# Moving v's transposes, a convolution step, the output sums and parts of POOL's weight split within a delta-rule step, and halving the weight columns of three products

## The edit

TensorE transposes v ahead of the 128-token level and not behind the first solve. The output sums and the spread of the scales of head d come behind the inverse's second product of the same block size, on VectorE the sums likewise. The convolution step q2 comes behind the masks of level 16. POOL's split of the low weight part, one operation of 896 columns, becomes four: gate and keys stay in place, queries and values come behind the scaled masks; the gate projection waits for the first part alone. Level 64 and the two 64-token inverse products take 32 weight columns per product, with twice as many products.

```diff
@@ -211,7 +211,7 @@
                       "kq16", "kq32", "kq64", "kq128", "ev0", "ev1", "ev2", "ev4", "ev8", "ev16", "ev32",
                       "k64_ok", "t1_ok", "t2_ok", "t4_ok", "t8_ok", "t16_ok", "t32_ok", "s1_ok", "s2_ok", "s4_ok", "s8_ok", "s16_ok", "s32_ok", "r_ok", "og_raw", "st_ok",
                       "og_ok"],
-            "POOL": ["wh_lo", "g_sum", "os_ok", "kl2", "kl4", "kl8", "kl16", "kl32", "kl64", "kl128", "nh_ok",
+            "POOL": ["wf_lo", "wh_lo", "g_sum", "os_ok", "kl2", "kl4", "kl8", "kl16", "kl32", "kl64", "kl128", "nh_ok",
                      "mb0", "mb1", "mb2", "wo_ok", "rr_ok"],
         }
 
@@ -374,7 +374,7 @@
 
             def proj_g(u, p):
 
-                now(pe, u, "wh_lo")
+                now(pe, u, "wf_lo")
                 before(pe, u, "g_read")
                 older(pe, u, "v_norm")
                 three(bG, W_F, fh[:, :], fl[:, :], p, True, True).then_inc(S["proj_g"], 1)
@@ -383,6 +383,8 @@
 
                 bnk, w0 = {"k": (bX, W_K), "q": (bY, W_Q), "v": (bfirst_v if u.h == 0 else bX, W_V)}[n]
                 if t == 0:
+                    if n == "k":
+                        now(pe, u, "wh_lo")
                     if n == "v":
                         if u.h > 0:
                             now(pe, u, "cv3_k")
@@ -442,9 +444,10 @@
 
                 now(pe, u, "kq64", "kl64", "ev16")
                 for c in range(NC):
-                    rows = slice(c % 2 * H, (c % 2 + 1) * H)
-                    last = mm(bB[rows, c * P:(c + 1) * P].rearrange("p (k h) -> p k h", k=2),
-                              KL[:, c * P:c * P + 64], KQ[:, :, c * P + 64:(c + 1) * P], start=True, stop=True)
+                    for s in range(2):
+                        row = c % 2 * H + s * SB
+                        last = mm(bB[row:row + SB, c * P:(c + 1) * P].rearrange("p (k h) -> p k h", k=2),
+                                  KL[:, c * P + s * SB:c * P + (s + 1) * SB], KQ[:, :, c * P + 64:(c + 1) * P], start=True, stop=True)
                 last.then_inc(S["lv64_mm"], 1)
 
             def level128(u):
@@ -492,8 +495,9 @@
                 constant_wait(pe)
                 now(pe, u, "k64_ok", "t32_ok")
                 for c in range(NC):
-                    last = mm(bM[64:128, c * 64:(c + 1) * 64], LT64[p][0:64, c, :], Tm[0:64, c, :],
-                              start=True, stop=True)
+                    for s in range(2):
+                        last = mm(bM[H + s * SB:H + (s + 1) * SB, c * 64:(c + 1) * 64], LT64[p][0:64, c, s * SB:(s + 1) * SB],
+                                  Tm[0:64, c, :], start=True, stop=True)
                 last.then_inc(S["m64_mm"], 1)
 
             def inv_t64(u):
@@ -501,8 +505,9 @@
                 constant_wait(pe)
                 now(pe, u, "m64_ok", "s32_ok")
                 for c in range(NC):
-                    last = mm(bM[0:64, 256 + c * 64:256 + (c + 1) * 64], M64[64:128, c, :], Tt[64:128, c, :],
-                              start=True, stop=True)
+                    for s in range(2):
+                        last = mm(bM[s * SB:(s + 1) * SB, 256 + c * 64:256 + (c + 1) * 64], M64[64:128, c, s * SB:(s + 1) * SB],
+                                  Tt[64:128, c, :], start=True, stop=True)
                 last.then_inc(S["t64_mm"], 1)
 
             def solve_0(u, p):
@@ -584,16 +589,16 @@
                         dense(fill[h][0])
                         level_outputs(a.h, "before lv2")
                     level(a, h)
-                    if d and h == 2:
-                        out_norms(d)
                     if h > 2:
                         dense(fill[h][0])
-                    if d and h == 4:
-                        spread(d)
                     spare(a.h, h)
                     level_outputs(a.h, f"m{h}")
                     if b:
                         inv_t(b, h)
+                    if d and h == 2:
+                        out_norms(d)
+                    if d and h == 4:
+                        spread(d)
                     dense(fill[h][1])
                     level_outputs(a.h, f"t{h}")
                 if b:
@@ -602,12 +607,12 @@
                     level64(a)
                 if b:
                     inv_t64(b)
+                v_turn(a, b, c)
                 if a:
                     level128(a)
                 spare(a.h, 64)
                 if b:
                     solve_0(b, 1 - p)
-                v_turn(a, b, c)
                 if c:
                     key_norms(c)
                     diagonal(c)
@@ -1239,13 +1244,15 @@
 
                 for h in LEVELS[1:]:
                     up(a, h)
-                    if h == 2 and d:
-                        out_norms(d)
-                    if c:
+                    if c and h < 16:
                         between(fill[h][0])
                     if b:
                         inv_t(b, h)
+                    if h == 2 and d:
+                        out_norms(d)
                     masks(a, p, h)
+                    if c and h == 16:
+                        between(fill[h][0])
                     spare(a.h, h)
                     if h == 4 and d:
                         scale_out(d)
@@ -1495,11 +1502,35 @@
                 before(gp, u, "rb_mm")
                 GT(rr[:, :], st[:, :], const(K_NHALF, NC), ALU.pow).then_inc(S["rr_ok"], 1)
 
-            def split(u, p):
+            def split_part(p, w0, w1):
+
+                cols = slice(w0 * P, w1 * P)
+                return GT(wlo[p][:, cols], wraw[:, cols], whi[p][:, cols].bitcast(F32), ALU.subtract)
+
+            def split_gate(u, p):
 
                 now(gp, u, "wh_hi")
                 older(gp, u, "proj_v")
-                GT(wlo[p][:, :], wraw[:, :], whi[p][:, :].bitcast(F32), ALU.subtract).then_inc(S["wh_lo"], 1)
+                split_part(p, W_F, W_K).then_inc(S["wf_lo"], 1)
+
+            def split_keys(p):
+
+                split_part(p, W_K, W_Q)
+
+            def split_queries(p):
+
+                split_part(p, W_Q, W_V)
+
+            def split_values(u, p):
+
+                split_part(p, W_V, W_V + KT).then_inc(S["wh_lo"], 1)
+
+            def split(u, p):
+
+                split_gate(u, p)
+                split_keys(p)
+                split_queries(p)
+                split_values(u, p)
 
             def step(a, b, c, d, e, p):
 
@@ -1522,7 +1553,8 @@
                 up(a, 32)
                 spare(a.h, 32)
                 if e:
-                    split(e, p)
+                    split_gate(e, p)
+                    split_keys(p)
                 if c and a.h == 0:
                     gate_sum(c)
                 up(a, 64)
@@ -1530,6 +1562,9 @@
                 if c:
                     up(c, 1)
                     scaled_masks(c, 0)
+                if e:
+                    split_queries(p)
+                    split_values(e, p)
                 if b:
                     out_squares(b, 1 - p)
 
```

## The program it belongs to

```python
q = l2norm(silu(conv4(xn @ Wq))) * 128**-0.5
k = l2norm(silu(conv4(xn @ Wk)))
v = silu(conv4(xn @ Wv))
g = exp(-softplus(xn @ Wfa @ Wfb + dt_bias) * exp(A_log))   # per channel
beta = sigmoid(xn @ Wb)

def step(S, qt, kt, vt, gt, bt):
    S = S * gt[..., None]
    delta = (vt - kt @ S) * bt
    S = S + outer(kt, delta)
    return S, qt @ S

o = rmsnorm(o) * norm_w * sigmoid(xn @ Wga @ Wgb)
x = x + o @ Wo + ffn(xn)                                     # ffn: silu(up) * gate, down, ternary weights
```

## Baseline

| | |
|---|---|
| median of 3 runs | 530.42 us (529.62 to 530.58) |
| the profiled execution | 532.74 us; span of its slowest core 531.0 us |
| spans of all cores | 521.0 to 531.0 us |
| PE busy | 467.6 us (88%) |
| DVE busy | 407.1 us (77%) |
| ACT busy | 336.4 us (63%) |
| POOL busy | 324.2 us (61%) |
| granted TensorE clock of the slowest core | 0.953 |

### One profiled run, no edit

How to read it: one execution, slowest core, us unless ns; L and a number is a source line. 1 busy time by engine, 2 the same in 40 slices (tenths; PEclk the granted TensorE clock), 3 DMA queues, 4 the chain that set the end, 5 groups by cost and what they waited for, 6 DMA issues and landing times. The chain is left out here.

```text
span 531.0 us, 22546 instructions; the slowest of 8 cores (521.0 to 531.0 us)
## 1 busy us (share of the span) xinstructions
PE 467.6 (88%) x9298; PEld 359.3 (68%) x9298; DVE 407.1 (77%) x921; ACT 336.4 (63%) x701; POOL 324.2 (61%) x422
## 2 busy tenths in 40 slices
PE   1867688899999999999999999999999999999995
PEld 1556576676767676767676767677767676777674
DVE  5997776969898989798989897979797989754212
ACT  2455484667777777677777776767677776614120
POOL 2046584758686868586868685858586868461101
PEclk9978789979999999899999998989899999999996
DMA  8910001010101010101010101010101000000001
GB/s 243 314 41 2 1 1 36 9 36 6 40 7 38 9 37 9 37 9 37 9 38 7 38 9 38 8 37 8 38 5 41 3 8 9 2 4 6 2 2 41
DMA packets 6437, 16.83 MB, mean 32 GB/s; under 512 B 960, under 2 KB 3136, under 8 KB 5824
## 3 DMA queue, kind: packets, MB, share of 16 engines
q1 hardware_dynamic: 6336, 15.39, 9.1%
HBM read 14.86 MB, written 0.52 MB: 29 GB/s over the span
## 5 line engine op out<-in xcount | busy, mean ns | idle before, releaser
L1457 POOL TENSOR_TENSOR G<-G 128x256 f32<-128x256 f32 (+2 forms) x96 | 66.8, 695 | 73.0 <-PE bank L437 47.7
L1112 DVE SCALAR_TENSOR_TENSOR acc<-bank,smalls,acc 128x510 f32<-128x510 f32 x144 | 106.4, 739 | 4.7 <-ACT acc L802 3.4
L1148 DVE TENSOR_TENSOR KQ<-KQ,G 128x512 f32<-128x512 f32 (+1 forms) x112 | 83.9, 749 | 17.3 <-PE bank L446 11.1
L1465 POOL TENSOR_TENSOR KL<-KL,G 128x256 f32<-128x256 f32 x96 | 70.5, 734 | 4.7 <-PE bank L446 4.6
L870 ACT ACTIVATE M<-bank 128x256 f32<-128x256 f32 x80 | 30.3, 379 | 54.1 <-PE bank L468 47.4
L437 PE MATMUL bank<-KQ,KL 128*64 128x64 f32 x1280 | 55.3, 229 | 2.8 <-POOL KL L1465 1.7
L1475 POOL TENSOR_TENSOR osq<-osq,qsq 128x512 f32<-128x512 f32 x16 | 20.5, 1283 | 59.0 <-ACT osq L935 59.0
L1488 POOL TENSOR_TENSOR mb<-cst,b2n 128x128 f32<-128x128 f32 x96 | 42.8, 465 | 21.3 <-DVE b2n L1135 21.3
L437 PEld LDWEIGHTS bank<-KQ,KL 128*64 128x64 f32 x1280 | 44.4, 138 | 12.8 <-issue 10.2
L371 PE MATMUL bank<-xh,whi 128*128 128x512 f32 x96 | 48.0, 500 | 2.4 <-DVE acc L1112 1.4
L802 ACT ACTIVATE acc<-bank,smalls 128x512 f32<-128x512 f32 x48 | 33.0, 687 | 25.4 <-PE bank L373 25.0
(11 more groups left out here) (159 smaller groups left out, 1215.4 us busy)
## 6 DMA issues: line engine op xcount, KB each, us to landing
wraw<-wh_dram SPq DMA_DIRECT2D x16, 448.0 KB, 3.3
wo<-wo_dram SPq DMA_DIRECT2D x1, 2048.0 KB, 19.8
slots<-wup_dram SPq DMA_DIRECT2D x1, 1024.0 KB, 9.5
slots<-wgt_dram SPq DMA_DIRECT2D x1, 1024.0 KB, 12.8
slots<-wdn_dram SPq DMA_DIRECT2D x1, 1024.0 KB, 15.1
wgb<-wgb_dram SPq DMA_DIRECT2D x16, 64.0 KB, 1.8
xt<-x_dram SPq DMA_DIRECT2D x1, 512.0 KB, 3.7
out_dram<-xt SPq DMA_DIRECT2D x2, 256.0 KB, 2.0
```

What stands on the lines that cost most here:

```text
L1112: STT(a, s, smalls[:, u.h, c0 + 3 - j:c0 + 4 - j], a, ALU.mult, ALU.add).then_inc(S[f"cv{j}_{n}"], 1)
L1148: TT2(o, o, g, ALU.mult).then_inc(S[f"kq{2 * h}"], 1)
L1457: GT(G[2 * h][:, :].unsqueeze(2), g2[:, :, 0, :], g2[:, :, 1, :], ALU.mult)
L1465: GT(o, s, g, ALU.mult).then_inc(S[f"kl{2 * h}"], 1)
```

## Expected

TensorE, busiest at 88% of the span, was taken to bound the kernel, its waits being recoverable. Gains of 0.45 and 0.4 us made 0.85 us per step, 12 us over 14 steps: 530.4 to 518.5 us, range 511 to 526.

## Measured

New time over old: 0.9688, so faster.

The changed kernel takes 513.15 us (median of 4 runs, 512.27 to 515.22); the kernel before, beside it, 530.02 us (529.33 to 530.58). The ratio is 0.9688, with a 95% interval of 0.9656 to 0.9720: 16.9 us less. The profiled execution took 515.22 us, its slowest core 513.4 us. Some runs show the cores of a die at a lower clock, and every time given here leaves them out (three of six runs with the output sums put back, one of seven with the 64 columns put back).

What follows compares the result with a forecast made beforehand.

Steps and rivals of the forecast that it cites:

- That alone gains little: Transposes of v moved into TensorE's wait ahead of the 128-token level: only about 0.1 us left, ScalarE's copy bounding the stretch.
- The earlier start of the level: 128-token level starts sooner through shorter 64-token products and VectorE's scaling sped by 0.2 to 0.4 us: 0.45 us per step.
- Two column groups side by side: In the 64-token products ahead of the 128-token level: shorter by 0.1 to 0.2 us in all.
- The middle: Mid-step, output sums no longer hold up the inverse's products and VectorE gets input sooner: 0.4 of 0.50 us of waits.
- The way to the other side: Key projection waits for the split's second half; if POOL slowed, about 0.3 us net lost per step, 535 us; slower 0.05.

## Review

### Why the prediction was right and where it was wrong

The time forecast, 518.5 us within 511 to 526 us, held the measured 513.15 us, and the direction was right. The way there was wrong in its main step.

**Main cause.** The largest part of the gain is the four transposes of v in TensorE's wait ahead of the 128-token level. The kernel before with this part alone took 517.68 us, ratio 0.9758, against 513.15 us and 0.9688 for the whole change: about three quarters of the gain. It works twice. TensorE does 0.5 us of work in a wait of 0.6 to 0.9 us and has it off the stretch behind; the undisturbed step falls from 25.93 to 25.50 us. And the clock holds: 16 of the 17 falls of the granted clock to 0.50 in the steps of the kernel before begin at the end of just this wait, and with the transposes in it no core shows one. On the slowest core this is 6.8 us of the 12.4 us that 13 steps gain; on the median core it is 1.6 us. The shorter split of POOL, told below, takes the same wait away by another road: with the whole change except the transposes the wait is 0.12 us in place of 0.86 us, none of the falls that began with the level is left, and the kernel takes 517.26 us. So the transposes are worth 12 us as the first part and 4 us as the last.

**"That alone gains little": wrong.** The prediction had TensorE come early to the cross product of the solve and wait there for ScalarE's copy of the level, so that 0.1 us would be left. That copy belongs to another head. The cross product works for head a-1 and reads the copy made one step earlier; in this step it waits only for the first solve's values. The trace of the changed kernel has it starting 0.25 us before this step's copy ends, and the stretch from the level to the output product went from 5.58 to 5.07 us. In the changed kernel with the transposes put back it was 5.58 us again. Two events that lay 0.19 us apart in the timeline had been read as cause and effect, without the buffer's owner being looked up.

**The clock: left out.** The profile page of the kernel before showed single slices at 0.8 of the clock among the steps, and the sum had no term for them; the falls behind the wait cost some 1.6 us each. The page "TensorE: Matmul & The Clock Gate" of the Trainium skill says, in the section "Part 1: The HAM clock gate", that a gate passes half or all of the clock, depending on how busy the array has lately been; the trace agrees, with 1.00 before the wait of 0.87 us and 0.50 behind it.

**The earlier start of the level, 0.45 us: about right in size, wrong in its cause.** From the 64-token products to the level it went from 2.70 to 2.36 us in the steps shown, with the transposes now in that stretch. The prediction named VectorE's scaling. With a POOL operation of four columns added, which moves almost no data, VectorE's scaling stayed at 0.43 us and yet the level waited; it started 0.10 us behind POOL's own 64-token scaling, as it did in the kernel before. The long split held up POOL's queue. With the split back as one operation the step grew by 0.52 us and the kernel took 517.31 us. VectorE's scaling is indeed slow beside the split, 1.06 us in the step shown before and 1.23 us in that run, but nothing waited for it last. The page "GPSIMD Engine Reference" of the Trainium skill has, under "1. Specifications", that this engine shares its SBUF interfaces with VectorE, with contention for VectorE instructions with two SBUF inputs; these rows agree, 0.43 us against 1.06 and 1.23 us.

**Two column groups side by side, 0.1 to 0.2 us: wrong in sign.** The products took 0.64 us with 32 columns and 0.65 to 0.68 us with 64. With 64 columns back the kernel took 507.94 us, ratio 0.9559: the 32 columns cost 5 to 7 us of what the rest had gained, by pauses of TensorE of up to 1.7 us and falls of the clock behind them. Each pause ends 1.3 to 1.6 us behind a 16 KB packet of instructions, and 22 of 24 such packets had started right behind a load of weights; by these traces the 384 products more put the borders of the packets there, though no run moves the load or the borders alone.

**The middle, 0.4 us: about right in the traces, not settled in the time.** From the output product to the 64-token products the median step went from 17.64 to 17.31 us, 0.33 us less. With sums, spread and convolution back the undisturbed step grew by 0.24 us and the runs took 513.7 to 515.9 us. With VectorE's waits gone, TensorE waited 0.8 us per step for POOL ahead of the 32-token level.

**The way to the other side: did not come.** The prediction feared that the key projection would wait for the second half of POOL's split. In the changed kernel TensorE stood idle 0.0 us ahead of its projections from 120 to 440 us.

That the time came out inside the range is in part luck: the term that was left out (the clock) and the one that was denied (the transposes) gained what the columns cost beyond the forecast, and some more.

### What to carry to other kernels

Fill a wait of TensorE with work that is ready, even where the chain behind it seems bound: a wait of 0.6 to 0.9 us can cost a fall of the clock, some 1.6 us per fall here. Before a wait is put down to a neighbour in the timeline, look up which head or step owns the buffer, and test the releaser that the profile names by holding up one engine alone. Try each part of a bundled change alone: here one part took back about a quarter of what the others had gained, and two parts took away the same wait. Where TensorE stops without a wait that the profile names, look at the packets of instructions and at the loads ahead of them: 384 products more were enough to move such stops behind a load.

### What the runs showed of the hardware that was not expected

- Waits of TensorE of only 0.62 to 0.93 us, with the engine busy before them, were followed by a granted clock of 0.50, though only in 16 of about a hundred steps of the eight cores.
- TensorE stopped for over 0.5 and up to 2.1 us where the profile shows nothing that it waited for. All 160 such stops in the eight kernels end 1.2 to 1.7 us behind a 16 KB packet of instructions, at the same place, give or take one, of runs of 256 instructions, and the longest, 1.70 us in the changed kernel and 2.08 us with a POOL operation added to it, come where that packet had started right behind a load of weights.
- Halving the weight columns of a product of 64 columns, with two column groups side by side, left its time unchanged (0.64 us against 0.65 to 0.68 us).
